# Linear attention in 17 half-row steps: one batch row's attention beside the other's MLP

## What was changed

The loop over layers is unrolled into 17 steps. Step i runs the attention half of row i % 2 in layer i // 2 beside the MLP half of step i - 1, which is the other row. Weights have two buffers. The query bias (`q1`) and the scaling of the first normalisation (`ln_apply_act`, with `ln_shift` on VectorE) go to ScalarE; the sums that prepare biases go to GpSimd. The up products use two PSUM banks instead of four. The first half of the last normalisation runs in step 16.

```diff
-    Wq, Wkv, Wo = sb("Wq", [P, P]), sb("Wkv", [P, 2 * P]), sb("Wo", [P, P])
+    Wq, Wkv, Wo = sb("Wq", [P, 2, P]), sb("Wkv", [P, 2, 2 * P]), sb("Wo", [P, 2, P])
...
+    LAST = 2 * NL1
...
+    def where(i, j):
+
+        return i // 2, 2 * (i % 2) + j, 2 * i + j
...
+            for i in range(LAST + 1):
+                if i:
+                    attention_sum(i - 1, 0)
+                    attention_sum(i - 1, 1)
+                    shift(i - 1, 0)
+                if i < LAST:
+                    kv_bias(i, 0)
+                if i:
+                    shift(i - 1, 1)
+                if i < LAST:
+                    phi_q(i, 0)
+                    kv_bias(i, 1)
+                    phi_k(i, 0)
+                    phi_q(i, 1)
+                    phi_k(i, 1)
+                    states(i)
+                    divide(i, 0)
+                else:
+                    last_affine(0)
+                    last_affine(1)
+                if i:
+                    hidden_sum(i - 1, 0)
+                if i < LAST:
+                    divide(i, 1)
+                if i:
+                    hidden_norm(i - 1, 0)
+                    hidden_sum(i - 1, 1)
+                    hidden_norm(i - 1, 1)
...
         @block.tensor
...
+            turn(0, 0)
+            for i in range(LAST + 1):
+                if i < LAST:
+                    queries(i, 0)
+                    keys_values(i, 0)
+                    turn(i, 1)
+                    queries(i, 1)
+                    keys_values(i, 1)
+                if i:
+                    turn2(i - 1, 0)
+                    turn2(i - 1, 1)
+                    up(i - 1, 0)
+                if i < LAST:
+                    state(i)
+                if i:
+                    up(i - 1, 1)
+                if i < LAST:
+                    attend(i, 0)
+                if i:
+                    down(i - 1, 0)
+                if i < LAST:
+                    attend(i, 1)
+                if i:
+                    down(i - 1, 1)
+                if i < LAST:
+                    turn_att(i, 0)
+                    turn_att(i, 1)
+                    project(i, 0)
+                if i + 1 < LAST:
+                    turn(i + 1, 0)
+                if i < LAST:
+                    project(i, 1)
...
         @block.scalar
...
+            def phi_query(i, j):
+                l, g, n = where(i, j)
+                e.wait_ge(s["q"], n + 1)
+                e.wait_ge(s["bq1"], l + 1)
+                wait(e, "qf", n - 1)
+                e.activation(q1[:, j, :], ps[:, 0, :], ACT.Identity, bias=bq1[:, l % 2, :]).then_inc(s["q1"], 1)
+                e.activation(qe[:, j, :], ps[:, 0, :], ACT.Exp, bias=colA[:, l % 2, 2:3]).then_inc(s["qe"], 1)
...
+            def norm(i, j):
+                l, g, n = where(i, j)
+                ln_apply_act(c, e, lna, nmrA, s["shA"], g, l)
...
+            for i in range(LAST + 1):
+                if i < LAST:
+                    take(i, 0)
+                    phi_query(i, 0)
+                if i:
+                    norm(i - 1, 0)
+                if i < LAST:
+                    take(i, 1)
+                    exp_key(i, 0)
+                if i:
+                    norm(i - 1, 1)
+                if i < LAST:
+                    phi_query(i, 1)
+                if i:
+                    take2(i - 1, 0)
+                if i < LAST:
+                    exp_key(i, 1)
+                if i:
+                    take2(i - 1, 1)
+                    gelu(i - 1, 0)
+                    gelu(i - 1, 1)
+                if i < LAST:
+                    take_att(i, 0)
+                    take_att(i, 1)
```

More of the change, by code:

```diff
@@ L2067, in linear_attention_phase @@
     attT, h1T = sb("attT", [P, NT * P]), sb("h1T", [P, NT * P])
+    hid = sb("hid", [P, 2, 4, 512])
+    nmrA = sb("nmrA", [P, NT])
     ln0 = layernorm_steps(c, st, "la0", c.x, z)
@@ L2071, in linear_attention_phase, with cols, pair, weights_a @@
     lnf = layernorm_steps(c, st, "laf", base, z)
-    mlp = mlp_buffers(c, st, "la", W1, colB[:, 2:6], W2, h1T)
     s = {n: c.sem("la_" + n) for n in (
[3 rows of a table removed]
[3 rows of a table added]
     ps = c.ps
-    NA, NB = 8, 5
+    LAST = 2 * NL1
     def token(t):
         return slice(t * P, (t + 1) * P)
-    def pair(g, k):
-        return ps[:, 2 * k + g % 2, 0:2 * (P + HL1)].rearrange("p (t n) -> p t n", t=2)
+    def where(i, j):
+        return i // 2, 2 * (i % 2) + j, 2 * i + j
+    def cols(g):
+        return slice(g * 512, (g + 1) * 512)
+    def pair(k):
+        return ps[:, 1 + k, 0:2 * (P + HL1)].rearrange("p (t n) -> p t n", t=2)
     def kslice(g):
         return kv[:, GT * g:GT * g + GT, 0:P]
[L2090 to L2094, removed]
+    def weights_a(e, l):
+        e.wait_ge(s[f"wA{l % 2}"], 80 * (l // 2 + 1))
+    def weights_b(e, l):
+        e.wait_ge(s[f"wB{l % 2}"], 64 * (l // 2 + 1))
+    def wait(e, name, v):
+        if v > 0:
+            e.wait_ge(s[name], v)
     with nc.Block() as block:
@@ L2114, in _ @@
[L2114 to L2121, removed]
+            d = c.dram
+            for l in range(NL1):
+                k = l % 2
+                if l >= 2:
+                    e.wait_ge(s["y1"], NG * (l - 1))
+                e.dma_start(Wq[:, k, :], d["la_Wq"][l]).then_inc(s[f"wA{k}"], 16)
+                e.dma_start(Wkv[:, k, :], d["la_Wkv"][l]).then_inc(s[f"wA{k}"], 16)
+                e.dma_start(Wo[:, k, :], d["la_Wo"][l]).then_inc(s[f"wA{k}"], 16)
+                e.dma_start(colA[:, k, :], d["la_colA"][l]).then_inc(s[f"wA{k}"], 16)
+                e.dma_start(rowA[:, k, :, :], d["la_rowA"][l].partition_broadcast(P)).then_inc(s[f"wA{k}"], 16)
+                if l >= 2:
+                    e.wait_ge(s["y2"], NG * (l - 1))
+                e.dma_start(W1[:, k, :], d["la_W1"][l]).then_inc(s[f"wB{k}"], 16)
+                e.dma_start(W2[:, k, :, :], d["la_W2"][l].rearrange("(f p) d -> p f d", p=P)).then_inc(s[f"wB{k}"], 16)
+                e.dma_start(colB[:, k, :], d["la_colB"][l]).then_inc(s[f"wB{k}"], 16)
+                e.dma_start(rowB[:, k, :, :], d["la_rowB"][l].partition_broadcast(P)).then_inc(s[f"wB{k}"], 16)
@@ L2123, in _, with prepare @@
+            e.dma_start(rowF[:, :, :], d["la_rowF"].partition_broadcast(P)).then_inc(s["wF"], 16)
         @block.gpsimd
         def _(e):
+            def prepare(l):
+                k = l % 2
+                weights_a(e, l)
+                e.tensor_scalar(rowA[:, k, 3, :], rowA[:, k, 3, :], 1.0, None, ALU.add).then_inc(s["bk1"], 1)
+                e.tensor_scalar(bq1[:, k, :], colA[:, k, 2:3], 1.0, None, ALU.add).then_inc(s["bq1"], 1)
+                e.tensor_tensor(sumA[:, k, :], rowA[:, k, 1, :], rowA[:, k, 2, :], ALU.add).then_inc(s["sumA"], 1)
+                weights_b(e, l)
+                e.tensor_tensor(sumB[:, k, :], rowB[:, k, 1, :], rowB[:, k, 2, :], ALU.add).then_inc(s["sumB"], 1)
@@ new lines, in attention_base @@
+            def attention_base(i, j):
+                l, g, n = where(i, j)
+                if l == 0:
+                    e.wait_ge(ln0["out"], GT * g + GT)
+                else:
+                    e.wait_ge(lnb["out"], (l - 1) * NT + GT * g + GT)
+                e.tensor_tensor(grp(base, g), grp(z, g), rows4(rowA[:, l % 2, 0, :]), ALU.mult).then_inc(s["g0"], 1)
+                e.wait_ge(s["g0"], n + 1)
+                e.wait_ge(s["sumA"], l + 1)
+                e.tensor_tensor(grp(base, g), grp(base, g), rows4(sumA[:, l % 2, :]), ALU.add).then_inc(s["base1"], 1)
@@ L2125, in _, with hidden_base @@
+            def hidden_base(i, j):
+                l, g, n = where(i, j)
+                e.wait_ge(lna["out"], l * NT + GT * g + GT)
+                e.tensor_tensor(grp(base, g), grp(z, g), rows4(rowB[:, l % 2, 0, :]), ALU.mult).then_inc(s["g1"], 1)
+                e.wait_ge(s["g1"], n + 1)
+                e.wait_ge(s["sumB"], l + 1)
+                e.tensor_tensor(grp(base, g), grp(base, g), rows4(sumB[:, l % 2, :]), ALU.add).then_inc(s["base2"], 1)
             e.memset(kv[:, :, 2 * P:2 * P + 1], 1.0).then_inc(s["ones"], 1)
@@ L2127, in _ @@
                 ln_rstd(c, e, ln0, g)
[L2128 to L2148, removed]
+            for i in range(LAST + 1):
+                if i < LAST and i % 2 == 0:
+                    prepare(i // 2)
+                if i:
+                    for j in range(2):
+                        ln_rstd(c, e, lna, where(i - 1, j)[1], where(i - 1, j)[0])
+                if i < LAST:
+                    for j in range(2):
+                        attention_base(i, j)
+                if i:
+                    for j in range(2):
+                        hidden_base(i - 1, j)
+                    for j in range(2):
+                        ln_rstd(c, e, lnb, where(i - 1, j)[1], where(i - 1, j)[0])
             for g in range(NG):
@@ L2153, in _ @@
         def _(e):
[L2154 to L2167, removed]
@@ L2251, in _, with attention_sum, shift @@
```

(210 more changed lines are left out.)

250 lines of the change are left out of this document (15 added, 235 removed), and 6 rows, old and new, of the table s.

## The computation

```python
def layer(h, p):
    q = _phi((h @ wq + bq_).reshape(b, s, H, DH))     # _phi(t) = elu(t) + 1
    k = _phi((h @ wk + bk_).reshape(b, s, H, DH))
    v = (h @ wv + bv_).reshape(b, s, H, DH)
    kv = jnp.einsum('bshd,bshm->bhdm', k, v)
    z = 1.0 / (jnp.einsum('bshd,bhd->bsh', q, k.sum(axis=1)) + 1e-06)
    att = jnp.einsum('bshd,bhdm,bsh->bshm', q, kv, z).reshape(b, s, d)
    h = h + att @ wo + bo_
    h = _ln(h, g1_, be1_)
    y = jax.nn.gelu(h @ w1 + c1_, approximate=False) @ w2 + c2_
    return (_ln(h + y, g2_, be2_), None)
h, _ = jax.lax.scan(layer, x, params)
return _ln(h, gf, bef)
```

## The kernel as it stood

| what | before |
|---|---|
| time, median of 3 (lowest to highest) | 2479.31 us (2477.6 to 2485.79) |
| time of the profiled execution | 2476.87 us |
| its span | 2475.0 us |
| PE / PEld / DVE / ACT / POOL busy | 85% / 52% / 70% / 49% / 23% |
| granted TensorE clock, whole span | 0.938 of full |
| one layer of the linear attention (from one load of `la_Wq` to the next) | 71.67 us |

### Its profile

The page is one execution under the profiler, slowest core; times in us unless marked ns, Lnnn a source line. Parts: engine busy times, 40 slices in busy tenths (PEclk is TensorE's granted clock), DMA queues, the critical chain, the costliest instruction groups (busy, mean ns, idle before and its releaser), DMA issues. The chain is left out here.

```text
span 2475.0 us, 42442 instructions
## 1 busy us (share of the span) xinstructions
PE 2092.6 (85%) x15601; PEld 1277.7 (52%) x15601; DVE 1740.0 (70%) x4100; ACT 1216.3 (49%) x2044; POOL 569.4 (23%) x438
## 2 busy tenths in 40 slices
PE   4999999998699999999978888888864678888756
PEld 2677777777444454454446666666643411111344
DVE  5677777775556555655577777777778789999667
ACT  2555455552354445444424334333323389999633
POOL 2323333332300100100024443434431200000221
PEclk9899999999899999999989999999986889999978
DMA  1000000000145434435410000000000040100000
GB/s 61 12 12 12 12 7 12 12 12 7 31 122 146 135 94 122 115 96 143 136 49 22 21 21 10 21 16 17 21 0 0 22 170 18 35 18 18 20 0 18
DMA packets 95704, 112.24 MB, mean 45 GB/s; under 512 B 30460, under 2 KB 69172, under 8 KB 95540
## 3 DMA queue, kind: packets, MB, share of 16 engines
q1 hardware_dynamic: 86323, 109.77, 15.7%
q10 hardware_dynamic: 9216, 0.27, 0.2%
HBM read 99.50 MB, written 10.49 MB: 44 GB/s over the span
## 5 line engine op out<-in xcount | busy, mean ns | idle before, releaser
L2637 DVE TENSOR_REDUCE qc_mx<-ps 128x1 f32<-128x1024 f32 x256 | 298.7, 1215 | 17.7 <-PE ps L2653 17.6
L2612 ACT ACTIVATE qc_E<-ps,qc_mx 128x1024 f32<-128x1024 f32 x256 | 284.7, 1114 | 28.1 <-DVE qc_mx L2637 27.9
L1247 DVE TENSOR_TENSOR mx_sg<-mx_sg,mx_us 128x512 f32<-128x512 f32 x192 | 134.3, 700 | 226.0 <-ACT mx_us L1633 225.7
L1629 ACT ACTIVATE mx_sg<-ps 128x512 f32<-128x512 f32 x192 | 114.6, 597 | 209.0 <-PE ps L1401 208.9
L2653 PE MATMUL ps<-qa_qs,qa_ks 64*128 64x512 bf16 x512 | 155.7, 392 | 54.4 <-ACT qc_E L2612 44.9
L1401 PE MATMUL ps<-mx_zT,mx_w 128*128 128x512 f32 x384 | 197.9, 597 | 2.5 <-DMA mx_w<-in_moe_w 2.5
L1404 PE MATMUL ps<-mx_zT,mx_w 128*128 128x512 f32 x384 | 197.0, 595 | 0.0
L1414 PE MATMUL ps<-mx_sg,mx_w 128*128 128x512 f32 x384 | 195.1, 594 | 1.5 <-DMA mx_w<-in_moe_w 1.3
L2662 PE MATMUL ps<-qc_E,qc_vz 128*32 128x512 f32 x1024 | 140.6, 623 | 5.7 <-DVE qc_vz L2631 2.9
L2653 PEld LDWEIGHTS ps<-qa_qs,qa_ks 64*128 64x128 bf16 x512 | 28.0, 94 | 227.0 <-ACT qc_E L2612 211.4
L1633 ACT ACTIVATE mx_us<-ps 128x512 f32<-128x512 f32 x192 | 114.6, 597 | 50.1 <-PE ps L1404 50.0
(11 more groups left out here) (422 smaller groups left out, 4525.6 us busy)
## 6 DMA issues: line engine op xcount, KB each, us to landing
mx_cb<-mx_rows SPq DMA_DIRECT2D x64, 384.0 KB, 3.5
mx_cb<-mx_rows SPq DMA_DIRECT2D x64, 256.0 KB, 4.0
mx_w<-in_moe_w SPq DMA_DIRECT2D x96, 128.0 KB, 2.1
mx_cb<-mx_rows SPq DMA_DIRECT2D x64, 128.0 KB, 3.7
mx_w<-in_moe_w SPq DMA_DIRECT2D x96, 64.0 KB, 3.6
gdn_Ab<-gdn_blocks SPq DMA_DIRECT2D x16, 256.0 KB, 3.2
la_W<-in_la_W SPq DMA_DIRECT2D x16, 256.0 KB, 2.9
qa_qs<-qk_rows SPq DMA_DIRECT2D x8, 512.0 KB, 4.0
```

Source lines behind the costliest of these rows:

```text
L1247: e.tensor_tensor(sg[:, r, :], sg[:, r, :], us[:, r, :], ALU.mult).then_inc(s["au"], 1)
L2612: e.activation(E[:, t % 3, h, :], slot(u), ACT.Exp, bias=mx[:, u % 8:u % 8 + 1], accum_out=zs[:, u % 8:u % 8 + 1]).then_inc(s["drained"], 1)
L2637: e.tensor_reduce(mx[:, u % 8:u % 8 + 1], slot(u), AX, ALU.max, negate=True).then_inc(s["mx"], 1)
```

## On the chip

Run time went up by 0.99%.

| kernel | median us | ratio to the kernel before, 95% interval |
|---|---|---|
| before, in the runs beside it | 2482.39 (2477.6 to 2485.79) | |
| changed | 2506.18 (2500.82 to 2513.18) | 1.0099 [1.0063, 1.0134] |

The change makes the kernel 1.0% slower, about 24 us.

What follows compares the result with a forecast made beforehand. TensorE bounds the stretch and order sets the path: a step takes 30.4 + 4.5 + 2 = 37 us. Fifteen make 555, the ends 52, less 6, against about 580 before: about 20 us slower, 2498 us, range 2450 to 2535.

Steps and rivals of the forecast that it cites:

- VectorE's relief: In each layer VectorE loses the first normalisation's scaling and the query bias, some 10 us, so busy time does not limit it.
- 11.3 us from the last down product to the second query group: At the step boundary, VectorE and ScalarE work takes 11.3 us; TensorE has some 7 us of other work, idles about 4.5.
- About 2 us at the first Gelu: TensorE stalls about 2 us at the first Gelu: only two banks feed it, and a 1.28 us table load falls there.
- 30.4 us of TensorE's work in a step: TensorE's work for one step is half a layer's, about 30.4 us.
- The sum of 37 us: One step takes 30.4 + 4.5 + 2 = 37 us, against 35.8 for half a layer before.
- Table loads, counted once, in the Gelu stall: ScalarE gains a second pair of table loads, 1.28 us each; one falls in the 2 us stall at the first Gelu.
- The ends: Unpaired first attention and last MLP take an estimated 52 us; the final normalisation, half hidden under the last MLP, returns 6.
- The other side: TensorE's work packs closer and sums start earlier: a step takes 33.5 us, the kernel 2446 us; chance of faster 0.27.

## Review

### Why the prediction was right, and where it was not

The prediction said 2498 us, slower, and the kernel took 2506, 24 us more than the kernel before. It named the main cause, and the runs confirm it: at the boundary between two steps the queries, keys and values of the next half wait for one chain through VectorE (end of one normalisation, sum of the other) and ScalarE (bias, table load, exponential, scaling, take), and TensorE has nothing to put under it. In a layer these waits come twice and total 9.4 us, where the kernel before waited 5.7 us at the same products; all of TensorE's waits in a layer went from 10.7 to 13.6 us, and its busy time stayed (60.9 and 61.2). With nothing changed but the order of two pieces of work on that chain (the first attention sum ahead of the second hidden scaling, the take ahead of the scaling) the kernel took 2461.7 us, 17 less than the one before, and a step fell from 36.8 to 34.0 us in the mean. That the sum came within 8 us is in part luck, as the fourth step below shows.

Step by step:

- *VectorE's relief is worth nothing by itself.* Right: VectorE went from 52.8 to 44.4 us a layer, 8.4 less where some 10 were forecast, and the layer grew from 71.7 to 74.7 us.
- *11.3 us from the last down product to the second query group, against 7 us of TensorE's work; 4.5 us idle.* Right in size: in the trace it is 11.5 us (1579.24, where the down products end, to 1590.76), and TensorE waits 4.7. It comes in two pieces, though: 1.8 us ahead of the first queries, which share a PSUM bank with the projection that VectorE has still to add, and 2.9 ahead of the second. The prediction did not see the first.
- *About 2 us at the first Gelu.* 1.3 us, plus 0.5 at the start of the up products. The prediction laid it to two PSUM banks and a table load together; with Gelu replaced by an identity, and so no loads, the wait was gone although two banks still fed it.
- *30.4 us of TensorE's work in a step.* This term was mis-sized: half the busy time of a layer before contains products at half clock. At full clock it is 29.1 us (58.2 us in a layer of the kernel with the two changes of order, at clock 1.00). The sum of 37 us (36.8 measured) came out right by luck, since the changed kernel also lost clock: behind the two waits TensorE was granted 1.2 GHz for some 3 us at 12 of 14 boundaries between steps, and the key and value products took up to 3.6 us in place of 1.89. A step with that behind its second queries took 37.3 to 37.5 us, one without it 35.6 to 35.8. The prediction did not speak of the clock at all.
- *Table loads, counted once, in the Gelu stall.* Right for a step at full clock, too low for the whole kernel. With Gelu replaced by an identity in both kernels, the changed one went from 24 us above the kernel before to 4 below (2474.3) and the one before stayed, at 2477.5. A step at full clock became 1.2 us shorter, one load: the load ahead of the exponential lies beside VectorE's sums and shift, for which ScalarE then waits in its place. The 28 us are more than 16 steps of 1.2 because the clock also fell less often, at 9 boundaries. The Trainium skill, page "ScalarE: Activation LUTs", section "Table sets: the hidden batching unit", says that exponential and Gelu lie in different sets and each switch is a load; the trace agrees, with two loads of 1.28 us in every step, half a layer, where the kernel before had two in a layer.
- *The ends: an unpaired first and last step of 52 us, 6 given back by the last normalisation.* Slightly low. Five layers grew from 358.4 to 369.4 us, 2.2 us a layer or some 18 for eight; the other 6 of the 24 us are ends.
- *The other side: steps of 33.5 us if work packs closer and the sums start earlier, 2446 us.* That needed an order which the change does not have. With it the step was 34.0 us in the mean, 33.7 at full clock, and the kernel took 2461.7: the step was near, the ends again cost more.

Two explanations near at hand do not hold. The scaling moved to ScalarE is not the loss: with the first normalisation back on VectorE, where it made the shift, the kernel took 2564.8 us, as its second group then needs 4.2 us beside GpSimd. (No run moved the query bias back.) And the doubled table loads are not the whole cause, although taking them out closes the whole gap: with every load in place the two changes of order gain more. Loads and order lie on the same chain, so their prices overlap and do not add up. The clock does not set the changed kernel apart from the one before: over a layer it was 0.94 and 0.93. What the falls cost within the changed kernel was not separated by a run of its own; steps with a fall behind the second queries and steps without one differ by 1.7 us.

### What to carry to other kernels

When two independent halves are interleaved, write down for the boundary which engine each half needs there. Here both normalisations ended at the same place, on the same two engines, so the overlap filled small waits inside the attention half and made a larger one between the halves. Then order the programs of the helping engines by what frees TensorE first (a PSUM bank, a transposed group), and let work that is needed later, such as a scaling, come behind it. Count a switch of ScalarE's table once per interleaved step, not once per layer, and ask of each load whether another engine's work ends later there: with both loads of a step taken out, TensorE's wait behind one of them fell by 1.3 us and behind the other by 0.1.

### What the runs showed of the hardware

- The granted clock did not follow the sum of the waits at a boundary. In the changed kernel (two waits of 1.8 and 2.9 us with products between them) it fell to half at 12 of 14 boundaries. With the first attention sum moved ahead of the second hidden scaling (one wait of 3.2 to 3.6 us) it fell at all 14, with the take moved ahead of ScalarE's scaling (1.8 and 1.3 us) at 3. With both moved (one of 1.3 us) it fell at none, but in 4 of 13 steps a little later, behind waits of 0.6 and 1.2 us. A fall behind the second queries made a step of the changed kernel 1.7 us longer, so an edit that wins 1.5 us of waiting can also win that.
- A table load took 1.28 us and the exponential behind it started at once (1586.48 + 1.28, start at 1587.77). The Trainium skill, page "ScalarE: Activation LUTs", section "What ACT_TABLE_LOAD costs", adds a drain of about 1.38 us to each switch; no such gap is in this trace, and the measurement decides.
- Four scalings of 128x128 took 1.11 us on VectorE alone and 4.22 beside GpSimd's additions and products, with the first normalisation back on VectorE. In the kernel before, the last four of one layer took 3.16 us beside the same work, just ahead of TensorE's longest wait (3.9 us for VectorE's key and value bias). On ScalarE four took 1.64 us, beside GpSimd too.
